# Mamba's gate on ScalarE and GpSimd: a copy out of PSUM and a multiplication, in place of one instruction of VectorE

## The chip, the cores and the metric

The kernel runs on all 8 cores of one Trainium2 chip, each core on its own batch element of 2048 tokens (the transformer part at the end is computed on the same 2048 tokens). The metric is the device time of the slowest core in microseconds (us). Before the change it is 2987.8 us, the median of three runs (2981.83 to 2992.01).

## The reference, cut to what matters

One layer is Mamba, then a feed-forward block, attention and the feed-forward block again, each behind a LayerNorm and added to x. The change touches the last lines of Mamba:

```python
xz = x @ in_proj_w
xb, zb = jnp.split(xz, 2, axis=-1)
xb = silu(conv(xb) + conv_b)
zb = silu(zb)
dt = softplus(dt @ dt_proj_w + dt_proj_b)
decay = exp(dt[..., None] * A)                    # 16 states per channel
inp = dt[..., None] * Bm[:, :, None, :] * xb[..., None]
h = dc * h + ic                                   # over 2048 time steps
y = einsum('bdn,bn->bd', h, c)
y = y + xb * D
out = y * zb @ out_proj_w                         # y * zb is the gate
```

## The kernel before, in words

Mamba has 2048 inner channels, which are 16 blocks of 128 partitions, and 2048 tokens, which are NQ = 4 quarters of TQ = 512. A **step** s is one block of one quarter, c = s % 16 the block and q = s // 16 the quarter: NSTEP = 64 steps. A step handles 16 states in 8 **pairs** P = 8s + p, p = 0 to 7. All engines walk over the same 512 pairs, each in its own instruction stream, and meet by semaphores.

Per pair: ScalarE computes two decays, exp(dt * A), 128x512 float32 (`decay`); TensorE forms the inputs of the pair in PSUM (`inp`, eight small matmuls); VectorE runs two scans over time, h = dc * h + ic (`scan`, L1495). Per two pairs: GpSimd saves the last column of h (`hc`, L966) and multiplies four states by C in one instruction of 2048 elements per partition (L971); TensorE sums these products into the PSUM bank `C.py` (`sum_y`, L1188), after a matmul pair that puts xb * D there at the start of a step (L1183).

Per step there are further: GpSimd's v = dt * xb for the next step (`v`, L956), TensorE's transposition of it (`v_transpose`, L1151), ScalarE's copy of the transposed v (`v_copy`, L1341), softplus for dt (L1334), the silu of z (L1304) and of xb (L1312), and the projections and convolution on TensorE. `decay`, softplus and silu take tables of their own on ScalarE, so each step has three table loads.

The **gate** (`gate`, L1505 on VectorE) reads `C.py` and the silu of z from the ring `C.yz` and writes the product back into the ring. `C.py` is one bank, so the next step's `sum_y` may start only when the gate has read it: it waits for `ve_yz`. The gate of step s-1 stands behind pair p = 3 of step s on VectorE; on TensorE the first `sum_y` of step s stands at p = 4, ahead of `v_transpose(s + 1)`.

The order around the pairs is made ahead of time by `MambaPlan.walk`: for each pair it fills three lists `side[P, 0..2]`, and every engine goes through the same lists and takes from them what is its own. ScalarE's loop over the pairs is:

```python
        if P + 2 < NPAIR:
            decay(P + 2)
        side(M.side[P, 0])
        side(M.side[P, 1])
        if p == 4 and s + 1 < NSTEP:
            v_copy(s + 1)
        side(M.side[P, 2])
```

GpSimd's loop issues its cast DMA of the step at p = 1 (steps 7 to 38 and 40 to 47, and a few early ones), `hc` at p = 1, 3, 5, 7, and then the three lists; `v(s + 1)` is in the list of p = 0. After the last pair the list `M.outro` holds the last gate, the last output projection and the normalisation of x for the feed-forward block.

The semaphores by which the loops hold each other: `scan` waits for `pe_inp`, `act_exp` and, over a ring of four, `gp_hc`; `decay(P + 2)` waits for `ve_scan` of P - 1, a ring of four; `sum_y` waits for `gp_hc` and, at the start of a step, `ve_yz`; `v_copy` waits for `pe_vt`.

Of the kernel before, what the change touches and what calls it, by code (L numbers as in the profile page):

```python
# [6 lines left out]
F32 = mybir.dt.float32  # L7
# [3 lines left out]
ALU = mybir.AluOpType  # L11
# [9 lines left out]
TQ = 512  # L21
# [32 lines left out]
    "act_sq", "act_mean", "act_rstd", "act_apc", "act_xbp", "act_z", "act_xb",  # L54
    "act_dtraw", "act_bcr", "act_dt", "act_vT", "act_exp",

    "ve_var", "ve_sub", "ve_xn", "ve_cd", "ve_bt", "ve_dg", "ve_add",
    "ve_scan", "ve_dd", "ve_yz",

    "gp_wi", "gp_v", "gp_cy", "gp_hc",  # L60

# [37 lines left out]
class Chip:  # L99
# [106 lines left out]
    def mamba_buffers(self):  # L206
# [35 lines left out]
        self.dtraw = [al([128, TQ], BF16) for _ in range(2)]  # L242
        al([128, 96], F32)
        self.sqb = [al([128, TQ], BF16) for _ in range(2)]
# [52 lines left out]
class MambaPlan:  # L297
# [221 lines left out]
    def walk(self):  # L519
# [17 lines left out]
        for s in range(NSTEP):  # L537
# [9 lines left out]
            for p in range(8):  # L547
# [7 lines left out]
                if p == 3 and s >= 1 and s - 1 not in self.z_done:  # L555
                    self.flush_silus()
                self.now = self.side[P, 1]
                self.flush_adds(P)
                if p == 4 and s + 1 < NSTEP:
# [373 lines left out]
def gp_mamba(gp, C, M):  # L933
    d, S = C.dram, C.sem

    def side(items):
        for it in items:
            if it[0] == "ld_wi" and M.ip[it[1:]] < 16:
                n = M.ip[it[1:]]
                f = n % 3 + 1  # L940
                gp.wait_ge(f"m_wi{n % 3}", 16 * (n // 3 + 1))
                gp.wait_ge("pe_ip", n - 2)
                gp.wait_ge(f"m_ws{n % 3}", 16 * (n // 3))
                gp.e.tensor_copy(
                    out=flat(C.wi[n % 3]).rearrange("p (a b) -> p a b", a=2),
                    in_=C.stage[f]).then_inc(S["gp_wi"], 1)
                if n == 12:
                    cast_in(4)
            elif it[0] == "v":
                v(it[1])  # L950

    def v(s):
        gp.wait_ge("act_dt", s + 1)
        gp.wait_ge("act_xb", s + 1)
        gp.wait_ge("pe_vt", s)
        gp.e.tensor_tensor(out=C.vv, in0=C.dtt[s % 2], in1=C.xbs[s % NXB],  # L956
                           op=ALU.mult).then_inc(S["gp_v"], 1)

    def hc(J):
# [59 lines left out]
def pe_mamba(pe, C, M):  # L1019
# [104 lines left out]
    def out_proj(kind, q, m):  # L1124
        n = 8 * q + m
        name = ("o", q, m)
        pe.wait_ge(f"m_wo{n % 2}", 16 * (n // 2 + 1))
        pe.wait_ge("ve_yz", 16 * q + 16)
        lo = 0 if kind == "o0" else 8
# [42 lines left out]
    def sum_y(J):  # L1172
        s, j = divmod(J, 4)
        if j == 0:
# [5 lines left out]
            pe.wait_ge("act_xb", s + 1)  # L1180
            pe.wait_ge("ve_yz", s)
            for w in range(2):
# [32 lines left out]
def act_mamba(act, C, M):  # L1215
    S = C.sem

    def side(items):
        for it in items:
            kind = it[0]  # L1220
            if kind == "st":
                statistics(*it[1:])
            elif kind == "rs":
                root(it[1])
# [13 lines left out]
    def statistics(q, k):  # L1238
# [14 lines left out]
        if k < 7:  # L1253
# [4 lines left out]
        act.e.activation(out=C.mean[q > NQ], in_=C.work(M.bank["sta", q]),  # L1258
                         func=AF.Copy).then_inc(S["act_mean"], 1)

    def root(q):
# [110 lines left out]
def ve_mamba(ve, C, M):  # L1372
    S = C.sem

    def side(items):
        for it in items:
# [7 lines left out]
            elif kind == "ld_cd" and it[1] < 16:  # L1384
                diagonal_c(it[1])
            elif kind == "bt":
                b_diagonals(it[1])
            elif kind == "add":
                residual(*it[1:])
            elif kind == "yz":  # L1390
                gate(it[1])

# [108 lines left out]

    def gate(s):
        ve.wait_ge("pe_sum", 4 * s + 4)
        ve.wait_ge("act_z", s + 1)
        ve.e.tensor_tensor(out=C.yz[s % NYZ], in0=C.py, in1=C.yz[s % NYZ],  # L1505
                           op=ALU.mult).then_inc(S["ve_yz"], 1)

    ve.wait_ge("m_id", 16)
# [17 lines left out]
    for P in range(NPAIR):  # L1526
# [4 lines left out]
        side(M.side[P, 0])  # L1531
        if p == 3 and s >= 1:
            gate(s - 1)
        side(M.side[P, 1])
# [242 lines left out]
def sp_ffn(sp, C, f):  # L1777
# [18 lines left out]
    def magnitude(n):  # L1796
# [6 lines left out]
        if n < 4:  # L1803
            sp.wait_ge("pe_inp", NPAIR)
            sp.wait_ge("ve_yz", NSTEP)
            if n > 1:
# [655 lines left out]
```

## Time and profile before

| | before |
|---|---|
| median of three runs | 2987.8 us |
| the profiled execution, its own time | 2982.72 us |
| its span (slowest core, core 4) | 2980.8 us |
| spans of the eight cores | 2955.4 to 2980.8 us |
| Mamba's loop over the steps | about 125 to 1563 us of the span |
| VectorE (DVE) busy | 1876.8 us, 63% |
| ScalarE (ACT) busy | 1788.5 us, 60% |
| GpSimd (POOL) busy | 1382.3 us, 46% |
| TensorE (PE) busy | 2429.1 us, 81% |

The profile page cuts the span into 40 slices of 74.5 us. In slices 3 to 20, Mamba, VectorE shows 7 to 9 tenths and mostly 9, ScalarE 6 to 9, GpSimd 5 to 9, TensorE 5 to 8. Behind them, in the feed-forward blocks and attention, VectorE and GpSimd are nearly idle and TensorE shows 9. The shares of the whole span are therefore no guide; what counts is the loop over the steps. In the rows below, an idle time in brackets or behind a bar is the time the engine stood still before the instruction, with what ended it.

### The profile page before, as it was taken

What the parts mean: (1) busy time and instruction counts of PE and PEld (TensorE: products, weight loads), DVE (VectorE), ACT (ScalarE), POOL (GpSimd) and SP (SyncE); (2) the same over time, 40 slices, a digit from 0 to 9 for tenths busy, and PEclk for the clock granted to TensorE, in tenths of its full rate; (3) what the DMA queues carried; (4) which work ended last, traced back from release to release, by engine and by line L of the source; (5) the groups of instructions that cost most, each with busy time, mean ns of one, the idle gap of its engine ahead of it and who ended that gap; (6) DMA issues with size and microseconds to landing.
All of it is one profiled execution on the core that took longest, in us unless ns stands there. A gap on an engine that the chain in (4) does not pass through costs nothing.

```text
span 2980.8 us, 48150 instructions; the slowest of 8 cores (2955.4 to 2980.8 us)
## 1 busy us (share of the span) xinstructions
PE 2429.1 (81%) x16340; PEld 1134.7 (38%) x16340; DVE 1876.8 (63%) x1903; ACT 1788.5 (60%) x2520; POOL 1382.3 (46%) x716
## 2 busy tenths in 40 slices
PE   6655887788877887776667999899878887999999
PEld 2222332233322333332223444344556663444444
DVE  3476999899989999999984643420367673301001
ACT  3465997689876887778762643653243433644643
POOL 2455997689976998888771100100171134100000
PEclk8767998899988999898878999999999997999999
DMA  6645333453344455230115676132101122222234
GB/s 187 155 102 87 82 90 100 119 131 89 71 113 132 109 110 116 65 125 14 47 58 194 187 228 180 57 126 76 39 16 37 30 57 66 64 77 76 78 92 145
DMA packets 129422, 292.35 MB, mean 98 GB/s; under 512 B 16576, under 2 KB 25216, under 8 KB 126736
## 3 DMA queue, kind: packets, MB, share of 16 engines
q1 hardware_dynamic: 125152, 254.37, 28.3%
q0 software_dynamic: 4032, 34.90, 7.6%
q8 instruction: 138, 2.26, 0.3%
q14 instruction: 100, 0.82, 0.1%
HBM read 295.74 MB, written 57.90 MB: 119 GB/s over the span
## 4 chain that ended last, share of the span: by engine, by line
PE 53%; DVE 16%; ACT 14%; issue 11%; DMA 4%; SPq 0%; DVEq 0%; POOL 0%; ACTq 0%; POOLq 0%
PE ps L1998 15%; PE ps L2015 15%; DVE X L1495 11%; ACT AR L1350 8%; PE ps L2077 5%; PE ps L1080 4%; PE ps L1188 3%; PE ps L1164 2%; PE ps L2149 2%; ACT L1350 1%; PE ps L1065 1%; DMA AR<-ip_bf 1%; ACT L1334 1%; DVE AR L1505 1%; PE ps L1094 1%
## 5 line engine op out<-in xcount | busy, mean ns | idle before, releaser
L1495 DVE TENSOR_TENSOR_SCAN X<-AR,ps 128x512 bf16<-128x512 f32 x1024 | 1201.0, 1243 | 80.8 <-PE ps L1164 69.1
L971 POOL TENSOR_TENSOR AR<-X 128x2048 bf16<-128x2048 bf16 x256 | 1040.4, 4064 | 56.4 <-DVE X L1495 56.3
L1350 ACT ACTIVATE AR<-AR 128x512 f32<-128x512 f32 x1024 | 652.4, 711 | 17.1 <-DVE X L1495 16.3
L1998 PE MATMUL ps<-AR 128*128 128x512 bf16 x2048 | 458.1, 387 | 9.1 <-ACT AR L1859 9.1
L1164 PE MATMUL ps<-AR 64*128 64x128 bf16 x4096 | 216.5, 229 | 289.1 <-DVE X L1495 275.5
L2015 PE MATMUL ps<-AR 128*128 128x512 bf16 x2048 | 444.3, 380 | 6.0 <-ACT AR L1859 6.0
L1960 DVE TENSOR_TENSOR X<-AR,X 128x512 f32<-128x512 f32 x64 | 43.4, 692 | 515.6 <-ACT AR L1900 515.2
L1859 ACT ACTIVATE AR<-AR 128x1024 bf16<-128x1024 bf16 x256 | 258.9, 1047 | 145.6 <-DMA AR<-w1c 79.0
L1080 PE MATMUL ps<-X,AR 128*128 128x512 bf16 x1024 | 279.5, 421 | 49.1 <-DMA AR<-ip_bf 23.3
L1188 PE MATMUL ps<-AR 128*128 128x512 bf16 x1024 | 306.8, 428 | 5.7 <-POOL AR L971 5.7
L1164 PEld LDWEIGHTS ps<-AR 64*128 64x128 bf16 x4096 | 131.1, 98 | 473.4 <-issue 473.2
L1998 PEld LDWEIGHTS ps<-AR 128*128 128x128 bf16 x2048 | 203.6, 100 | 265.6 <-issue 34.6
L1622 POOL TENSOR_TENSOR AR<-X 128x512 f32<-128x512 f32 x10 | 12.6, 1263 | 621.9 <-DVE X L1960 381.6
L2015 PEld LDWEIGHTS ps<-AR 128*128 128x128 bf16 x2048 | 200.7, 98 | 249.0 <-issue 8.6
L1882 ACT ACTIVATE AR<-ps,AR 128x1024 bf16<-128x1024 f32 x128 | 153.8, 1203 | 151.7 <-PE ps L1998 148.9
L2077 PE MATMUL ps<-AR 128*128 128x256 bf16 x1536 | 189.5, 285 | 28.6 <-DVE AR L2257 10.1
L1080 PEld LDWEIGHTS ps<-X,AR 128*128 128x128 bf16 x1024 | 104.6, 107 | 200.0 <-issue 111.0
L1900 ACT ACTIVATE AR<-ps,AR 128x512 f32<-128x512 f32 x64 | 46.2, 773 | 220.7 <-PE ps L2015 212.6
L2077 PEld LDWEIGHTS ps<-AR 128*128 128x128 bf16 x1536 | 153.1, 102 | 57.7 <-issue 33.1
L1341 ACT ACTIVATE AR<-ps 128x512 bf16<-128x512 bf16 x64 | 38.2, 597 | 182.9 <-PE ps L1151 182.9
L1188 PEld LDWEIGHTS ps<-AR 128*128 128x128 bf16 x1024 | 91.1, 105 | 125.9 <-issue 50.7
L1134 PE MATMUL ps<-AR 128*128 128x512 bf16 x512 | 124.5, 392 | 4.4 <-DMA AR<-op_bf 3.3
(142 smaller groups left out, 2494.7 us busy)
## 6 DMA issues: line engine op xcount, KB each, us to landing
AR<-w SPq DMA_DIRECT2D x64, 512.0 KB, 5.4
AR<-w1c SPq DMA_DIRECT2D x128, 256.0 KB, 2.7
AR<-w2c SPq DMA_DIRECT2D x128, 256.0 KB, 4.2
AR<-ip_bf SPq DMA_DIRECT2D x112, 256.0 KB, 4.1
AR<-x_fm SPq DMA_DIRECT2D x80, 256.0 KB, 4.9
AR<-op_bf SPq DMA_DIRECT2D x32, 512.0 KB, 5.1
AR<-cdg SPq DMA_DIRECT2D x48, 256.0 KB, 3.6
X<-ip_pk SPq DMA_DIRECT2D x16, 512.0 KB, 5.9
```

Source lines behind the costliest of these rows:

```text
L971: gp.e.tensor_tensor(out=flat(C.hc[J % 2]).rearrange("p (k e) -> p k e", k=2), in0=C.hh[J % 4], in1=C.cbc[q % 2][:, 2 * j:2 * j + 2, :], o ...
L1080: f = pe.e.matmul(b, C.wi[n % 3][:, k, :], C.xn[q % 2][k], start=(k == 0), stop=(k == 7))
L1134: f = pe.e.matmul(b, C.wo[n % 2][:, k, :], C.yz[(16 * q + k) % NYZ], start=(k == 0), stop=(k == 15))
L1164: f = pe.e.matmul(C.bank(2 * (P % 2) + h)[:, tb * 128:tb * 128 + 128], C.vT[s % 2][64 * h:64 * h + 64, tb * 128:tb * 128 + 128], C.dg[q % ...
L1188: f = pe.e.matmul(C.py, C.ident[:], C.hc[J % 2][:, n, :], start=False, stop=(j == 3 and n == 3))
L1350: act.e.activation(out=C.dec[P % 4][:, n, :], in_=C.dtt[s % 2], func=AF.Exp, scale=C.av[:, c, 2 * p + n:2 * p + n + 1]).then_inc(S["act_ex ...
L1495: f = ve.e.tensor_tensor_scan(out=C.hh[J % 4][:, P % 2, n * TQ:(n + 1) * TQ], data0=C.dec[P % 4][:, n, :], data1=b[:, :, n], initial=0.0 i ...
L1859: act.e.sign(out=w, in_=w).then_inc(S["act_sign"], 1)
L1882: act.e.activation(out=C.hact[:, m, :], in_=C.pair(2 * ((40 * (hx % 2) + m) % 3)), func=AF.Gelu, scale=C.al1_t[:, m:m + 1], bias=C.b1_t[:, ...
L1998: i = pe.e.matmul(pairs[m][:, ch * 512:ch * 512 + 512], C.wu[n % NW][:, k, :], xn[ch][:, k, :], start=(k == 0), stop=(k == 7))
L2015: i = pe.e.matmul(b[:, ch * 512:ch * 512 + 512], C.wu[n % NW][:, k, :], C.hact[:, kk, ch * 512:ch * 512 + 512], start=(kk == 0), stop=(kk ...
L2077: f = pe.e.matmul(b[:, 0:256], C.wts[i][:, j, k * 128:k * 128 + 128], C.xu(w)[:, k, :], start=(k == 0), stop=(k == 7))
```

## The change

VectorE no longer has the gate. ScalarE's `sum_out(s)` copies the bank `C.py` to a float32 buffer `C.yt` in SBUF (128x512), and GpSimd's `gate(s)` multiplies `C.yt` by the silu of z and writes the ring. `C.yt` is a single buffer. `sum_y` of the next step now waits for the copy (`act_y`), the output projection and the later loads for `gp_yz`. Both new instructions stand in the list `side[P, 1]` of p = 4, at the front.

```diff
-        al([128, 96], F32)
+        self.yt = al([128, TQ], F32)
...
                 self.now = self.side[P, 1]
+                if p == 4 and s >= 1:
+                    self.now.append(("yz", s - 1))
                 self.flush_adds(P)
...
+    def gate(s):
+        gp.wait_ge("act_y", s + 1)
+        gp.wait_ge("act_z", s + 1)
+        gp.e.tensor_tensor(out=C.yz[s % NYZ], in0=C.yt, in1=C.yz[s % NYZ],
+                           op=ALU.mult).then_inc(S["gp_yz"], 1)
...
-        pe.wait_ge("ve_yz", 16 * q + 16)
+        pe.wait_ge("gp_yz", 16 * q + 16)
...
-            pe.wait_ge("ve_yz", s)
+            pe.wait_ge("act_y", s)
...
+    def sum_out(s):
+        act.wait_ge("pe_sum", 4 * s + 4)
+        act.wait_ge("gp_yz", s)
+        act.e.activation(out=C.yt, in_=C.py,
+                         func=AF.Copy).then_inc(S["act_y"], 1)
...
-    def gate(s):
-        ve.wait_ge("pe_sum", 4 * s + 4)
-        ve.wait_ge("act_z", s + 1)
-        ve.e.tensor_tensor(out=C.yz[s % NYZ], in0=C.py, in1=C.yz[s % NYZ],
-                           op=ALU.mult).then_inc(S["ve_yz"], 1)
...
         scan(P)
         side(M.side[P, 0])
-        if p == 3 and s >= 1:
-            gate(s - 1)
         side(M.side[P, 1])
...
-            sp.wait_ge("ve_yz", NSTEP)
+            sp.wait_ge("gp_yz", NSTEP)
```

On ScalarE one cycle of a step in the second quarter, from one copy of the transposed v (L1341) to the next, stands like this in the program before. L1350 are the decays, L1304, L1312 and L1334 the silus and the softplus, L1287 to L1293 the input of the convolution.

```order
L1341 ACTIVATE AR<-ps 128x512
L1350 ACTIVATE AR<-AR 128x512 x6
L1304 ACTIVATE AR<-ps 128x512
L1312 ACTIVATE AR<-ps,AR 128x512 x2
L1334 ACTIVATE AR<-ps,AR 128x512
L1350 ACTIVATE AR<-AR 128x512 x2
L1287 ACTIVATE AR<-AR 128x3
L1290 ACTIVATE AR<-ps 128x512
L1293 ACTIVATE AR<-ps 128x3
L1350 ACTIVATE AR<-AR 128x512 x8
L1341 ACTIVATE AR<-ps 128x512
```

The same cycle in the changed program, where the copy of the transposed v is L1359, the decays L1368, and the new copy out of `C.py` L1276:

```order
L1359 ACTIVATE AR<-ps 128x512
L1368 ACTIVATE AR<-AR 128x512 x6
L1322 ACTIVATE AR<-ps 128x512
L1330 ACTIVATE AR<-ps,AR 128x512 x2
L1352 ACTIVATE AR<-ps,AR 128x512
L1368 ACTIVATE AR<-AR 128x512 x2
L1305 ACTIVATE AR<-AR 128x3
L1308 ACTIVATE AR<-ps 128x512
L1311 ACTIVATE AR<-ps 128x3
L1368 ACTIVATE AR<-AR 128x512 x8
L1276 ACTIVATE AR<-ps 128x512
L1359 ACTIVATE AR<-ps 128x512
```

One instruction more, directly between the last decay and the copy of the transposed v; nothing else has moved. On GpSimd a step of the second quarter before, from v (L956) through the cast DMA to two of the four products with C (L971):

```order
L956 TENSOR_TENSOR AR<-AR 128x512
L86 DMA w1c<-w1pk 16x16384
L966 CAST AR<-X 128x4
L971 TENSOR_TENSOR AR<-X 128x2048
L966 CAST AR<-X 128x4
L971 TENSOR_TENSOR AR<-X 128x2048
L966 CAST AR<-X 128x4
L971 TENSOR_TENSOR AR<-X 128x2048
```

and in the changed program, where v is L960, the products L981 and the gate L966:

```order
L960 TENSOR_TENSOR AR<-AR 128x512
L86 DMA w1c<-w1pk 16x16384
L976 CAST AR<-X 128x4
L981 TENSOR_TENSOR AR<-X 128x2048
L976 CAST AR<-X 128x4
L981 TENSOR_TENSOR AR<-X 128x2048
L966 TENSOR_TENSOR AR<-AR 128x512
L976 CAST AR<-X 128x4
L981 TENSOR_TENSOR AR<-X 128x2048
```

The gate stands between the second and the third product of the step.

## Rows read from the trace of the kernel before

**Rows 1.** Groups of instructions: busy us, mean ns of one | idle before it <-releasers

```profile
L1495 DVE TENSOR_TENSOR_SCAN X<-AR,ps 128x512 bf16<-128x512 f32 x1024 | 1201.0, 1243 | 80.8 <-PE ps L1164 69.1 <-ACT AR L1350 11.4 <-POOL AR L971 0.3
...
L1505 DVE TENSOR_TENSOR AR<-ps,AR 128x512 bf16<-128x512 f32 x64 | 42.6, 666 | 6.4 <-PE ps L1188 6.4
...
L1341 ACT ACTIVATE AR<-ps 128x512 bf16<-128x512 bf16 x64 | 38.2, 597 | 182.9 <-PE ps L1151 182.9
```

**Rows 2.** Timeline of VectorE, second quarter: start us, us, instruction

```profile
661.23 0.66 DVE L1505 TENSOR_TENSOR AR<-ps,AR 128x512 bf16<-128x512 f32 x1
661.81 18.84 DVE L1495 TENSOR_TENSOR_SCAN X<-AR,ps 128x512 bf16<-128x512 f32 x16
680.57 0.66 DVE L1505 TENSOR_TENSOR AR<-ps,AR 128x512 bf16<-128x512 f32 x1
```

**Rows 3.** Stretches between gates: us, busy us of PE, PEld, DVE, ACT, POOL, clock

```profile
311.70:462.88 151.18, 128.37 (x1008) 55.62 (x1008) 150.20 (x145) 141.34 (x228) 146.75 (x81) 0.99 0.35 85
641.89:816.88 174.99, 143.64 (x1132) 62.65 (x1131) 174.17 (x154) 159.18 (x255) 164.84 (x91) 0.99 0.36 82
995.99:1174.83 178.84, 148.81 (x1132) 63.92 (x1131) 174.51 (x154) 159.62 (x255) 164.71 (x90) 0.95 0.46 94
462.88:641.89 179.01, 131.42 (x901) 54.70 (x901) 163.03 (x149) 122.81 (x184) 129.58 (x71) 0.87 0.46 127
...
1174.83:1562.94 388.11, 268.16 (x1924) 110.08 (x1924) 362.62 (x313) 279.97 (x400) 308.32 (x96) 0.85 0.22 67
```

**Rows 4.** The gate (L1505) alone in these stretches: DVE busy us (number of gates)

```profile
311.70:462.88 151.18, 5.33 (x8) 0.99 0.35 85
641.89:816.88 174.99, 5.95 (x9) 0.99 0.36 82
995.99:1174.83 178.84, 6.00 (x9) 0.95 0.46 94
...
1174.83:1562.90 388.07, 12.00 (x18) 0.85 0.22 67
```

**Rows 5.** Timeline of ScalarE, the same step as rows 2

```profile
657.16 5.00 ACT L1350 ACTIVATE AR<-AR 128x512 f32<-128x512 f32 x8
663.99 0.60 ACT L1341 ACTIVATE AR<-ps 128x512 bf16<-128x512 bf16 x1 [1.84 <-PE ps L1151]
...
674.17 1.33 ACT L1350 ACTIVATE AR<-AR 128x512 f32<-128x512 f32 x2
```

**Rows 6.** Timeline of ScalarE elsewhere: a copy of a PSUM bank to float32

```profile
878.06 0.60 ACT L1258 ACTIVATE AR<-ps 128x512 f32<-128x512 f32 x1 [1.16 <-PE ps L1067]
```

**Rows 7.** Timeline of TensorE, the same step as rows 2

```profile
662.04 0.59 PE L1183 MATMUL ps<-AR 128*128 128x512 bf16 x2 [0.18 <-DVE AR L1505]
...
663.42 0.41 PE L1151 MATMUL ps<-AR 128*64 128x128 bf16 x8
```

**Rows 8.** Timeline of GpSimd, the step of rows 2

```profile
656.30 1.16 POOL L956 TENSOR_TENSOR AR<-AR 128x512 bf16<-128x512 f32 x1
657.39 0.54 POOL L86 DMA_DIRECT2D w1c<-w1pk  x1
657.94 0.20 POOL L966 CAST AR<-X 128x4 f32<-128x4 bf16 x1
...
662.10 0.18 POOL L966 CAST AR<-X 128x4 f32<-128x4 bf16 x1
```

**Rows 9.** Timeline of VectorE at the end of the loop: the last gate

```profile
1562.94 0.69 DVE L1505 TENSOR_TENSOR AR<-ps,AR 128x512 bf16<-128x512 f32 x1 [6.44 <-PE ps L1188]
```

**Rows 10.** Two stretches of 20 us, columns as in rows 3

```profile
400.00:420.00 20.00, 14.71 (x129) 6.63 (x128) 20.00 (x20) 18.57 (x29) 19.61 (x11) 1.00 0.35 88
1400.00:1420.00 20.00, 12.48 (x100) 5.32 (x99) 19.18 (x18) 15.63 (x22) 17.06 (x6) 0.84 0.06 17
```

**Rows 11.** Timeline of a step in the fourth quarter, at the lower clock

```profile
1396.71 0.66 DVE L1505 TENSOR_TENSOR AR<-ps,AR 128x512 bf16<-128x512 f32 x1
...
1400.91 0.60 ACT L1341 ACTIVATE AR<-ps 128x512 bf16<-128x512 bf16 x1 [3.10 <-PE ps L1151]
```

More of the change, by code:

```diff
@@ L54 @@
     "act_sq", "act_mean", "act_rstd", "act_apc", "act_xbp", "act_z", "act_xb",
-    "act_dtraw", "act_bcr", "act_dt", "act_vT", "act_exp",
+    "act_dtraw", "act_bcr", "act_dt", "act_vT", "act_exp", "act_y",
     "ve_var", "ve_sub", "ve_xn", "ve_cd", "ve_bt", "ve_dg", "ve_add",
-    "ve_scan", "ve_dd", "ve_yz",
-    "gp_wi", "gp_v", "gp_cy", "gp_hc",
+    "ve_scan", "ve_dd",
+    "gp_wi", "gp_v", "gp_cy", "gp_hc", "gp_yz",
     "gp_lsum", "act_lsq", "pe_lsq", "pe_lmn", "ve_lst", "act_lrs",
@@ L950, in side @@
                 v(it[1])
+            elif it[0] == "yz":
+                gate(it[1])
     def v(s):
@@ L1222, in side @@
                 statistics(*it[1:])
+            elif kind == "yz":
+                sum_out(it[1])
             elif kind == "rs":
@@ L1389, in side @@
                 residual(*it[1:])
-            elif kind == "yz":
-                gate(it[1])
     def variance(q):
```

## The prediction, made before the changed kernel ran

> **What bounds the kernel now.** I read the page's slices first (VectorE at nine tenths through Mamba), then the groups of instructions, then the timeline of one step, engine by engine. In the groups [rows 1] the scans of VectorE come first: 1024 of them, 1201.0 us, and only 80.8 us of idle time before them in a loop of some 1440 us. The timeline shows what that means [rows 2]: sixteen scans without a gap in 18.84 us, a gate, sixteen scans again. From gate to gate it is 680.57 - 661.23 = 19.34 us. VectorE is the bound there.
>
> The busy times between gates [rows 3] tell which engines stand close behind. I divide them by the gates [rows 4]. First stretch, 8 steps: 18.90 us each, ScalarE busy 17.67, GpSimd 18.34. Second, 9 steps: 19.44, ScalarE 17.69, GpSimd 18.32. Third, 9 steps: 19.87, ScalarE 17.74, GpSimd 18.30. So in these 26 steps (those that also compute the next quarter's convolution) three engines are within 2.2 us of each other, and a saving of VectorE meets the next bound quickly. In the others there is room on ScalarE: in the last stretch, 18 steps, it is busy 15.55 of 21.56 us.
>
> **What the change removes.** 64 gates of 0.67 us [rows 1]. On VectorE an instruction starts a little before the one ahead has ended, so a gate is worth less than its duration. Fifteen starts of scans and one whole scan fill 18.84 us, thus sixteen starts take (18.84 - 1.24) / 15 x 16 = 18.77 us, and a step without its gate would be 19.34 - 18.77 = 0.57 us shorter [rows 1, 2]. Over 64 steps that is 36.5 us, the upper bound of the gain.
>
> **What it adds to GpSimd.** A multiplication of the same form as v (bf16 from a float32 and a bf16 operand, all in SBUF): 1.16 us, of which 657.39 - 656.30 = 1.09 us take up the engine [rows 8]. A step of GpSimd, without its waits, is 1.09 (v) + 0.55 (the cast DMA) + 4 x 4.16 (last column and product, from 657.94 to 662.10) = 18.28 us; with the gate 19.37 us, and 18.82 us in a step without a DMA. Against VectorE's 18.77 us that is a new bound, but one that ScalarE hides, as follows. The gate also stands between the second and third product; those behind it come 1.09 us later, at a place where GpSimd otherwise waits for a scan, so TensorE's sums wait for it little.
>
> **What it adds to ScalarE.** The copy: the nearest row is a copy of a bank to float32, 0.60 us [rows 6]. I count no table load for it, since the copy of the transposed v, also a Copy, has its decays right in front of it and behind it. The bounds for this operation are 0.52 us (back to back) and 0.60; I take 0.60, as a wait follows.
>
> The position costs more than the copy. Now the stream is: last decay, copy out of `C.py`, copy of the transposed v. That last one waits for v_transpose on TensorE, which stands behind the first sum of the step, which waits for `C.py` to be free. Until now VectorE freed the bank while ScalarE was still at its decays: the gate ended at 661.89, TensorE began at 662.04 and transposed at 663.42, and ScalarE, through with its decays at 662.16, waited 1.84 us and went on at 663.99 [rows 2, 5, 7]. From bank free to the copy of v it is 663.99 - 661.89 = 2.10 us. This wait was ScalarE's spare time; all its waits at this place sum to 182.9 us [rows 1]. With the change nobody frees the bank but ScalarE itself, so it must stand still for the whole 2.10 us after its own copy, in every step. Its cycle is then the busy time plus 0.60 - 0.08 (overlap of the neighbours) + 2.10 = busy + 2.62 us:
>
> first stretch 17.67 + 2.62 = 20.29 against 18.90: +1.39 x 8 = 11.1 us;
> second 20.31 against 19.44: +0.87 x 9 = 7.8 us;
> third 20.36 against 19.87: +0.49 x 9 = 4.4 us.
>
> That is 23.3 us more. ScalarE may be a little late before VectorE notices: the first decay for p = 2 starts at 674.17 and ends some 0.7 us later, and its scan is due 12 starts behind 661.81, at 675.9, so about 1.0 us is spare [rows 2, 5]. It is used up once in each of the three stretches: 20.3 us are left. GpSimd's 19.37 us stays below 20.3 and costs nothing beside it. What is queued behind the waiting copy on ScalarE are the decays for p = 7 and beyond, and VectorE waits for them; TensorE's inputs for p = 6 come late too, in the same 1.4 us.
>
> **The other 38 steps.** In the last stretch 15.55 + 2.62 = 18.2 us lies under VectorE's 21.56 - 0.57, so 18 x 0.57 = 10.3 us are saved. For the last gate see below. In the remaining 19 intervals (64 less 26, 18 and the last) VectorE is not alone: in the fourth row of rows 3 it is idle 16 of 179 us, while the output projection, the statistics and DMAs are waited for. The bounds are nothing and 0.57 each; I take half, 5.4 us. Together 15.7 us saved.
>
> **The tail.** The last gate runs alone, after 6.44 us of waiting for the sum [rows 9], and the output projection waits for it. Now a copy (0.60), a handover (0.15, as from 661.89 to 662.04 in rows 7) and a multiplication (1.16) replace 0.69 us: +1.2 us.
>
> **Sum:** 20.3 - 15.7 + 1.2 = +5.8 us on the profiled execution's 2982.7 us, which is 5.1 us below the median of the runs. Added to the median: 2987.8 + 5.8 = 2993.6, so 2994 us. The measurement of this kernel can tell about 0.3%, or 9 us, from no change, so the forecast lies in the upper part of "the same".
>
> **Rivals.**
> 1. *The engine that was the bound is relieved, and that decides.* If ScalarE reaches the copy early enough (because its decays are not really late at that point), the 2.10 us overlap with what it used to wait for, and each step gains 0.57 us: -36.5 + 1.2 = -35 us, 2952 us. For it: VectorE is the bound in rows 2, and 182.9 us of ScalarE's waiting. Against it: in rows 5 ScalarE arrives 0.27 us after the gate's end, not before. The Trainium skill, "Perfetto Trace Analysis", section "Optimizing Scalar/DVE Operations", says that where VectorE is saturated, moving some of its work to ScalarE or even GpSimd may make sense; by that advice this case would be the result. The trace has VectorE saturated as the page supposes, but it also shows the other two at 17.7 and 18.3 of 19.4 us.
> 2. *GpSimd becomes the bound and ScalarE does not.* Then steps with a DMA take 19.37 us: the first stretch gets 0.5 x 8 = 4 us longer, the second and third stay (-0.1 to -0.5), the other 37 give back their 15.7 us: about -13 us, 2975 us. For it: 18.28 us busy in rows 8. Against it: the chain on ScalarE is longer in every step.
> 3. *TensorE's clock falls* (slower). In the steady steps the granted clock is 1.00 (2.4 GHz throughout) at 14.71 us busy of 20, and 0.84 where TensorE is busy 12.48 of 20 and waits longer at a time [rows 10]. A step of 20.3 us with 15 us of matmuls has longer gaps, right at the wait for the bank. At the lower level (1.2 GHz) bank free to copy of v is 1400.91 - 1397.37 = 3.54 us [rows 11]: 1.44 us more in each of 26 steps, 37 us, 3031 us. It decides as soon as the wait comes at the lower level in most of these steps. The Trainium skill, "TensorE: Matmul & The Clock Gate", section "HAM oscillation — how this bites in real kernels", describes kernels that fall back again and again because they wait between short groups of matmuls; rows 10 agree that the stretch with more waiting has the lower clock. By that rule the time would be rival 3's.
>
> **How the numbers follow.** Forecast 0.62, rival 1 0.13, rival 2 0.08, rival 3 0.13, the rest, a copy that costs more than a Copy does elsewhere above all, 0.04. The forecast's own range is 2980 to 3008 us: the 19 doubtful steps give 0 to 11 us, ScalarE's lateness may be swallowed by rings (down to half of the 20 us) or the decay ring may add as much again. Of its 0.62, slower takes 0.27 (above 2997), the same 0.34, faster 0.01. Rival 2 counts 0.05 faster and 0.03 the same. Faster: 0.13 + 0.05 + 0.01 = 0.19. Slower: 0.27 + 0.13 + 0.04 = 0.44, rounded to leave the same 0.37. The range 2964 to 3026 leaves out most of rival 1 and the upper part of rival 3.
>
> **What would show it.** Right: on ScalarE the copy of the transposed v waits about 2.1 us in every step of the three stretches and never less than 2.0; gate to gate there (now by ScalarE's copies) is 20.2 to 20.4 us; VectorE shows new idle time before scans, ended by TensorE's inputs or by decays, some 1.4 us per step; GpSimd's gate takes 1.16 us; the fourth quarter is shorter by 10 us. Wrong: steps of 18.8 us (rival 1), 19.4 us with GpSimd without gaps (rival 2), a clock clearly below 0.99 in the first two stretches (rival 3). If the 19 mixed steps lose time, the halved saving was the wrong term.

## The result, and the profile after

The changed kernel takes 3015.6 us, the median on record; the kernel before took 2985.4 us beside it. The four executions that are compared took 3012.2 to 3017.6 us, and a fifth, in which four of the cores ran at a lower granted clock (0.85), took 3177.5 us and is left out. The ratio is 1.0097, with a 95% interval of 1.0075 to 1.0119: slower by about 30 us. The forecast was 2994 us, with a range of 2964 to 3026 us. Slower had the largest chance, and the time lies inside the range, but it is some 20 us above the forecast, and several of its terms missed.

The profiled execution took 3017.6 us, its slowest core has a span of 3016.0 us. The top of its page and the groups that answer to [rows 1], with the new gate (L966), the new copy (L1276), and TensorE's first matmul of a step's sum, which waits for the copy (L1193):

```profile
span 3016.0 us, 48344 instructions; the slowest of 8 cores (2985.6 to 3016.0 us)
...
PE 2433.3 (81%) x16340; PEld 1135.3 (38%) x16340; DVE 1850.9 (61%) x1839; ACT 1818.3 (60%) x2584; POOL 1449.2 (48%) x780
...
L1511 DVE TENSOR_TENSOR_SCAN X<-AR,ps 128x512 bf16<-128x512 f32 x1024 | 1200.6, 1242 | 129.6 <-PE ps L1174 111.1 <-ACT AR L1368 17.4 <-POOL AR L981 0.3
L966 POOL TENSOR_TENSOR AR<-AR 128x512 bf16<-128x512 f32 x64 | 74.1, 1158 | 3.0 <-ACT AR L1276 3.0
L1193 PE MATMUL ps<-AR 128*128 128x512 bf16 x128 | 45.2, 440 | 49.1 <-ACT AR L1276 49.1
L1359 ACT ACTIVATE AR<-ps 128x512 bf16<-128x512 bf16 x64 | 38.2, 597 | 177.3 <-PE ps L1161 177.3
L1276 ACT ACTIVATE AR<-ps 128x512 f32<-128x512 f32 x64 | 37.0, 578 | 14.2 <-PE ps L1198 14.2
```

VectorE is busy 26 us less, and stands still 129.6 us before its scans where it was 80.8 us. Most of that is ended by TensorE's inputs. The new idle time exceeds the work removed.

One step of the second quarter on ScalarE (core 0), to be read against [rows 5]: start, duration, instruction, and in brackets the idle time before it.

```profile
717.71 0.60 ACT L1359 ACTIVATE AR<-ps 128x512 bf16<-128x512 bf16 x1 [2.10 <-PE ps L1161]
...
730.22 5.00 ACT L1368 ACTIVATE AR<-AR 128x512 f32<-128x512 f32 x8
735.12 0.59 ACT L1276 ACTIVATE AR<-ps 128x512 f32<-128x512 f32 x1
737.80 0.60 ACT L1359 ACTIVATE AR<-ps 128x512 bf16<-128x512 bf16 x1 [2.10 <-PE ps L1161]
```

The copy frees the bank at 735.71, and the next instruction of ScalarE starts 2.10 us later. What happens in these 2.10 us stands in TensorE's timeline, as in [rows 7]:

```profile
735.85 0.59 PE L1193 MATMUL ps<-AR 128*128 128x512 bf16 x2 [1.16 <-ACT AR L1276]
...
737.23 0.41 PE L1161 MATMUL ps<-AR 128*64 128x128 bf16 x8
```

TensorE waits for the bank, puts in xb * D, adds the first products, and then transposes v. ScalarE stands still all the while, as the prediction's working had it. VectorE feels the same wait a step earlier, behind the copy of v at 717.71: it stands still 1.87 us before the scan at 719.97, then has 24 scans without a gap, and stands still again for 1.59 us at 749.79. The first 19 of these scans:

```profile
719.97 22.37 DVE L1511 TENSOR_TENSOR_SCAN X<-AR,ps 128x512 bf16<-128x512 f32 x19 [1.87 <-PE ps L1174]
```

The stretches of the steady steps, from one copy of the transposed v to the tenth after it (second and third quarter), and the middle of the first quarter's stretch; columns as in [rows 3]:

```profile
632.44:839.67 207.23, 166.73 (x1272) 71.67 (x1271) 189.86 (x163) 180.75 (x293) 194.40 (x111) 0.96 0.35 84
998.19:1205.74 207.55, 166.41 (x1272) 71.47 (x1271) 189.85 (x163) 180.63 (x293) 193.69 (x110) 0.96 0.52 98
...
320.00:475.00 155.00, 121.69 (x916) 52.18 (x917) 139.45 (x125) 129.98 (x210) 139.80 (x80) 0.94 0.30 74
```

VectorE was busy in 174.17 of 174.99 us [rows 3], now in 189.86 of 207.23: no engine is without gaps any more. A step there is 20.72 us, of which ScalarE is busy 18.08 and idle 2.65. The granted clock is 0.94 in the first stretch and 0.96 in the second, where [rows 3] show 0.99; in the third it is 0.96, against 0.95 before.

For all that follows I use one yardstick: the time from one copy of the transposed v to another, mean of the eight cores of a kernel's profiled execution, with the copies numbered by their step. It is worked out from the starts of that line. From the last copy of v to the end of the span it is 1451.5 us before and 1451.2 us after. The whole difference lies in the loop.

| copies of v | before | after | difference |
|---|---|---|---|
| 0 to 6 | 154.7 | 152.3 | -2.4 |
| 6 to 15 (steady) | 177.3 | 197.4 | +20.1 |
| 15 to 21 | 158.6 | 157.0 | -1.6 |
| 21 to 31 (steady) | 196.0 | 206.8 | +10.8 |
| 31 to 37 | 159.2 | 159.1 | -0.1 |
| 37 to 47 (steady) | 196.7 | 206.5 | +9.8 |
| 47 to 63 | 351.8 | 350.3 | -1.5 |
| all | 1394.2 | 1429.4 | +35.2 |

### The profile page after: what moved, and what is told of

It reads as the page before. It is cut to its first block, busy times and chain, and to the rows that moved or that the text cites. A ratio compares the mean times of both kernels' runs of the same rounds, so it can differ in the third digit from the quotient of the medians.

```text
span 3016.0 us, 48344 instructions; the slowest of 8 cores (2985.6 to 3016.0 us)
## 1 busy us (share of the span) xinstructions
PE 2433.3 (81%) x16340; PEld 1135.3 (38%) x16340; DVE 1850.9 (61%) x1839; ACT 1818.3 (60%) x2584; POOL 1449.2 (48%) x780
## 3 DMA queue, kind: packets, MB, share of 16 engines
q8 instruction: 138, 2.26, 0.3%
## 4 chain that ended last, share of the span: by engine, by line
PE 52%; ACT 18%; issue 11%; DVE 11%; DMA 6%; SPq 1%; POOL 1%; ACTq 0%; DVEq 0%; POOLq 0%
PE ps L2006 15%; PE ps L2023 14%; ACT AR L1368 11%; DVE X L1511 7%; PE ps L2085 5%; PE ps L1090 3%; PE ps L1198 3%; PE ps L2157 2%; PE ps L1144 1%; PE ps L1174 1%; ACT L1368 1%; PE ps L1104 1%; PE ps L1075 1%; ACT L1352 1%; PE ps L1193 1%
## 5 line engine op out<-in xcount | busy, mean ns | idle before, releaser
L1511 DVE TENSOR_TENSOR_SCAN X<-AR,ps 128x512 bf16<-128x512 f32 x1024 | 1200.6, 1242 | 129.6 <-PE ps L1174 111.1
L981 POOL TENSOR_TENSOR AR<-X 128x2048 bf16<-128x2048 bf16 x256 | 1040.6, 4065 | 38.7 <-DVE X L1511 37.6
L1368 ACT ACTIVATE AR<-AR 128x512 f32<-128x512 f32 x1024 | 651.9, 711 | 15.3 <-DVE X L1511 14.4
L2023 PE MATMUL ps<-AR 128*128 128x512 bf16 x2048 | 445.8, 381 | 10.3 <-ACT AR L1867 10.3
L1359 ACT ACTIVATE AR<-ps 128x512 bf16<-128x512 bf16 x64 | 38.2, 597 | 177.3 <-PE ps L1161 177.3
```

The lines of the kernel that those rows point to most:

```text
L981: gp.e.tensor_tensor(out=flat(C.hc[J % 2]).rearrange("p (k e) -> p k e", k=2), in0=C.hh[J % 4], in1=C.cbc[q % 2][:, 2 * j:2 * j + 2, :], o ...
L1368: act.e.activation(out=C.dec[P % 4][:, n, :], in_=C.dtt[s % 2], func=AF.Exp, scale=C.av[:, c, 2 * p + n:2 * p + n + 1]).then_inc(S["act_ex ...
L1511: f = ve.e.tensor_tensor_scan(out=C.hh[J % 4][:, P % 2, n * TQ:(n + 1) * TQ], data0=C.dec[P % 4][:, n, :], data1=b[:, :, n], initial=0.0 i ...
L2023: i = pe.e.matmul(b[:, ch * 512:ch * 512 + 512], C.wu[n % NW][:, k, :], C.hact[:, kk, ch * 512:ch * 512 + 512], start=(kk == 0), stop=(kk ...
```

## The experiments

The theory: ScalarE's copy frees the bank and then ScalarE must wait out TensorE's 2.10 us, whatever GpSimd does. Against it stood these: GpSimd's extra 1.09 us per step is the bound; VectorE's relief is worth nothing anyway; and, in the new trace, a slow instruction of VectorE in the first quarter. In the expectations these are theory 1 (ScalarE's wait), theory 2 (GpSimd) and theory 3 (the slow instruction). Those of e1 to e4 were written before any of the four ran.

**e1: the copy one pair earlier.** The item `yc` is ScalarE's copy (`sum_out`), `yz` is now GpSimd's gate alone. The wait for the bank then lies beside two more decays.

```diff
                 self.now = self.side[P, 1]
+                if p == 3 and s >= 1:
+                    self.now.append(("yc", s - 1))
                 if p == 4 and s >= 1:
```

> The changed kernel with ScalarE's copy out of C.py one pair earlier (in the list of p = 3, so that the two decays for p = 6 stand between it and the copy of the transposed v). Theory 1 (ScalarE stands still for the 2.10 us from the freed bank to the transposed v): the wait before the copy of v falls from 2.10 to 0.8-0.9 us in the steps of the second and third quarter, these steps fall from 20.1-20.7 us to about 19.4 us (GpSimd's sum), some 25 us less than the changed kernel: about 2990 us, 1.002 of before. Theory 2 (GpSimd's added multiplication sets the time): steps stay above 20 us and the kernel stays within 5 us of the changed one, 3013 us. Theory 3 (VectorE's instructions with two SBUF operands wait for GpSimd): steps get shorter but the 7 to 14 us in the first quarter remain.

Measured: 1.0022 [0.9996, 1.0049] against the kernel before; loop 1402.6 us, 27 less than the changed kernel. ScalarE in the same place as above (core 6):

```profile
738.08 0.58 ACT L1278 ACTIVATE AR<-ps 128x512 f32<-128x512 f32 x1
738.55 1.32 ACT L1370 ACTIVATE AR<-AR 128x512 f32<-128x512 f32 x2
740.83 0.60 ACT L1361 ACTIVATE AR<-ps 128x512 bf16<-128x512 bf16 x1 [0.95 <-PE ps L1163]
```

Two decays lie in the wait, 0.95 us of it is left, and copies 21 to 31 take 195.6 us, as before the change (196.0), though ScalarE still makes the copy and GpSimd the gate. So the position costs the 11 us there. It also bares the next bound: GpSimd stood still 1.3 us in such a step of the changed kernel (mean of the eight cores) and stands still 0.25 us in e1, whose median step there is 19.50 us, near the 19.37 us of the prediction. Copies 6 to 15, however, still take 194.7 us. In that quarter something else is at work.

**e2: ScalarE's part alone.** VectorE keeps the gate, ScalarE copies the bank behind it without use, and the next sum waits for that copy.

```diff
                 self.now = self.side[P, 1]
+                if p == 4 and s >= 1:
+                    self.now.append(("yc", s - 1))
...
             pe.wait_ge("ve_yz", s)
+            pe.wait_ge("act_y", s)
...
+    def sum_out(s):
+        act.wait_ge("ve_yz", s + 1)
```

> The kernel before with ScalarE's part alone: VectorE keeps its gate and GpSimd gets nothing, but ScalarE copies C.py behind the gate at p = 4 (to a buffer that nobody reads) and the sum of the next step waits for that copy. Theory 1: the steady steps take 20.1 to 20.7 us as in the changed kernel, the statistics steps of the fourth quarter too, and nothing is saved on VectorE: +30 to +40 us, about 3020 us, 1.011. Theory 2: the copy is hidden, 0 to +5 us. Theory 3: the diagonals on VectorE stay at 0.40 us each, and the time is that of theory 1 without the 7 to 14 us.

Measured: 1.0145 [1.0103, 1.0187], loop 1437.1 us, +42.9.

```profile
737.38 0.59 ACT L1269 ACTIVATE AR<-ps 128x512 f32<-128x512 f32 x1
740.07 0.60 ACT L1352 ACTIVATE AR<-ps 128x512 bf16<-128x512 bf16 x1 [2.10 <-PE ps L1153]
```

The wait is the same 2.10 us (core 7), and the median steps of the three steady stretches are those of the changed kernel to 0.02 us: 20.71, 20.57 and 20.56 us here, 20.72, 20.57 and 20.54 us there. Neither GpSimd's multiplication nor VectorE's relief changes a steady step; this part alone sets it.

**e3: GpSimd's part alone.** VectorE keeps the gate; GpSimd does a multiplication of 1.154 us at the gate's new place, on constants, which nobody waits for.

```diff
+                if p == 4 and s >= 1:
+                    self.now.append(("yg", s - 1))
...
+            elif it[0] == "yg":
+                extra(it[1])
```

> The kernel before with GpSimd's part alone: a multiplication of the same kinds (128x512, bf16 from float32 and bf16, constants as operands, result not used) stands at p = 4 on GpSimd. Theory 1: only GpSimd's own sum counts, so steps of the first quarter go from 18.7 to 19.4 us and those of the second and third stay at 19.4: +5 to +8 us. Theory 2: +25 to +35 us. Theory 3: on top of theory 1 one or two diagonals of the first quarter take 4 to 7 us in place of 0.40: +12 to +22 us, about 3002 us, 1.006.

Measured: 1.0095 [1.0054, 1.0135], loop 1423.3 us, +29.1: as much slower as the changed kernel. But none of it is in copies 21 to 31 or 37 to 47 (195.9 and 196.8 us). It lies in copies 6 to 15, 198.4 us, and before them. In part this is GpSimd's own sum, as theory 2 has it: the median step of copies 6 to 15 is 19.59 us, 18.72 us before. That is some 8 us in nine steps; the larger part is something else, and the view of one line shows it (durations in ns: least, median, most). It is the diagonal that VectorE makes once in each step of the first quarter; here are the kernel before, the changed one and e3, in this order, each on its slowest core:

```profile
L1452 DVE TENSOR_TENSOR AR<-AR x16: 394/401/1375, 122.3 to 481.1; 128x256 bf16<-128x256 bf16 x16
```

```profile
L1468 DVE TENSOR_TENSOR AR<-AR x16: 395/400/7124, 118.3 to 490.2; 128x256 bf16<-128x256 bf16 x16
```

```profile
L1465 DVE TENSOR_TENSOR AR<-AR x16: 394/478/6549, 123.5 to 508.0; 128x256 bf16<-128x256 bf16 x16
```

A product of 256 elements per partition that takes 0.40 us otherwise took 7.12 us once. In the changed kernel's timeline of both engines (core 0) stands what ran beside it:

```profile
370.03 4.04 POOL L981 TENSOR_TENSOR AR<-X 128x2048 bf16<-128x2048 bf16 x1
372.49 7.12 DVE L1468 TENSOR_TENSOR AR<-AR 128x256 bf16<-128x256 bf16 x1
374.18 4.04 POOL L981 TENSOR_TENSOR AR<-X 128x2048 bf16<-128x2048 bf16 x1
378.18 1.14 POOL L960 TENSOR_TENSOR AR<-AR 128x512 bf16<-128x512 f32 x1
```

VectorE's instruction starts while GpSimd is in a product, GpSimd goes on to the next product and to v without a gap, and VectorE's ends at 379.61, when GpSimd has ended v (379.32). The scans take 1.24 us inside GpSimd's products and outside them, and the old gate 0.67 us inside them. In the kernel before most diagonals started behind GpSimd's product or less than 0.05 us ahead of its end and took 0.40 us, and the one that started 0.32 us ahead of it took 0.61 us: they were spared by their phase, not by a wait. Summed over the 16 diagonals a core spends 7.6 us on them before, 17.2 us after (mean; 14.1 to 21.5), 22 to 34 us in e1, 27 to 38 in e3, and 7.4 to 7.8 in e2, which leaves GpSimd alone. That is the theory that e5 to e12 test. The Trainium skill, "GPSIMD Engine Reference", section "1. Specifications", says that GpSimd shares its SBUF interfaces with VectorE and that they contend when VectorE has an instruction with two SBUF inputs. The trace agrees: the diagonal is such an instruction, and it takes 0.40 or 7.12 us.

**e4: no gate at all.** The gate is left out; all that waited for it waits for the sum or for z.

```diff
             pe.wait_ge("act_xb", s + 1)
-            pe.wait_ge("ve_yz", s)
+            pe.wait_ge("pe_sum", 4 * s)
...
-        if p == 3 and s >= 1:
-            gate(s - 1)
```

> The kernel before without the gate: the product with the silu of z is left out, on every engine, and the waits for it go to the sum itself. It measures what VectorE's 64 gates are worth. Theory 1, by 0.57 us for each gate where VectorE is the bound: -25 to -36 us, about 2955 us, 0.990. If the saving is that large, the changed kernel's added 30 us stand for about 60 us of new waits; if it is only -10 us or less, the gates were mostly hidden and the new waits are about 40 us. Theory 3: GpSimd is later relative to VectorE here as well, so some diagonals of the first quarter may take 4 us or more.

Measured: 0.9893 [0.9869, 0.9916], loop 1369.1 us, -25.1.

```profile
639.96 60.27 DVE L1493 TENSOR_TENSOR_SCAN X<-AR,ps 128x512 bf16<-128x512 f32 x51
```

Fifty-one scans without a gap; the median steady step of the second quarter is 18.95 us. So VectorE's relief is worth some 25 us if nothing is put in its place, where the prediction's upper bound was 36.5 us. The three parts alone sum to 42.9 + 29.1 - 25.1 = +47 us, against 35.2 together. One reason is seen: with ScalarE slower, fewer diagonals fall into GpSimd's runs (32 us on them in e3, 17 us in the changed kernel).

**e5: the kernel before, its diagonals one pair later**, which puts them into GpSimd's product without touching the gate.

```diff
-        if p == 0 and s < 16:
+        if p == 1 and s < 16:
             diagonal_d(s)
```

> The kernel before, with nothing changed but the place of the 16 diagonals of the first quarter on VectorE (L1452, 0.40 us each): behind the scans of pair 0 in place of behind those of pair 7, that is at a time at which GpSimd's product is running. Theory 3 (a VectorE instruction with two SBUF operands waits for GpSimd's running instructions): the 16 take 2 to 8 us each in place of 0.40, together 40 to 100 us, and the kernel is slower by nearly that, 1.01 to 1.03 of before. Theories 1 and 2 have no reason for a change: 1.000.

Measured: 1.0115 [1.0056, 1.0173], from two executions (3012.9 and 3029.1 us), loop 1423.2 us, +29.0.

```profile
L1452 DVE TENSOR_TENSOR AR<-AR x16: 414/2536/2542, 128.8 to 506.4; 128x256 bf16<-128x256 bf16 x16
```

Eleven or twelve of a core's sixteen diagonals now take 2.54 us, 31 to 33 us in all. They start 2.26 us ahead of the end of GpSimd's product and end 0.28 us behind it. The same instruction, moved in time and nothing more, costs the kernel before as much as the whole change does.

**e6, e7, e8: the diagonals on ScalarE at p = 0**, in the kernel before, in the changed one and in e1. ScalarE makes them as two Copies of the identity with a scale per partition, 128x128 each. This should have taken the collision away. The first place below is ScalarE's loop, the second VectorE's.

```diff
+        if p == 0 and s < 16:
+            diagonal_d(s)
...
-        if p == 0 and s < 16:
-            diagonal_d(s)
         scan(P)
```

> The kernel before with these 16 diagonals made on ScalarE, by two copies of the identity with a scale per partition (L1452 is gone from VectorE). A control: VectorE saves at most 16 x 0.3 = 5 us, ScalarE gets 16 x 0.5 = 8 us more, which its waits for the transposed v take up in part. All theories: -4 to +5 us, 1.000.

> The changed kernel with the diagonals on ScalarE. Theory 3: the 7 to 14 us which one or two diagonals cost in the first quarter go, and ScalarE, which is the bound there, takes 16 x 0.5 = 8 us more; so -6 to +2 us against the changed kernel, 1.008 of before, and the steps of the first quarter are all 20.5 to 21.3 us, none above 22 but where a DMA is waited for. Theory 1: the second and third quarter stay at 20.1 to 20.7 us.

> The copy out of C.py at p = 3 (as in e1) and the diagonals on ScalarE. Theories 1 and 3 together: e1 without its 20 to 26 us of prolonged diagonals. Its loop then takes about 1380 us in place of 1394 before: -10 to -15 us, 2974 us, 0.996 of before. Theory 2 (GpSimd's added load sets the time): no gain over e1, 1.002.

Measured: 1.0157 [1.0129, 1.0185], 1.0257 [1.0206, 1.0308] and 1.0138 [1.0116, 1.0160]; loops 1441.0, 1465.2 and 1437.0 us. The control itself, e6, is 47 us slower than the kernel before, so the three say nothing on the collision. Part of what holds e6 up is seen at the projection's matmuls and on VectorE behind them, and in the waits of that line (core 3):

```profile
343.36 3.57 PE L1081 MATMUL ps<-X,AR 128*128 128x512 bf16 x8 [3.56 <-DMA AR<-ip_bf]
...
347.65 2.33 DVE L1498 TENSOR_TENSOR_SCAN X<-AR,ps 128x512 bf16<-128x512 f32 x2 [3.69 <-PE ps L1165]
...
  DMA AR<-ip_bf: 24.2, 9
```

Each diagonal is stored by SyncE's queue, in order, ahead of the next weights (`ip_bf`). ScalarE makes it behind the decays for p = 2 and so later than VectorE did; the store waits, and with it the load. TensorE waited nine times, 24.2 us. The mean of the eight cores is 24.8 us in e6 and 9.8 us in the kernel before, so these waits account directly for 15 of the 47 us; how the rest follows from them is not shown. A step that is moved drags what its queue has behind it.

**e9, e10, e11: the diagonals on ScalarE at p = 4, for the next step**, in the kernel before, in the changed one and in e1: early enough for the store.

```diff
+        if p == 4 and s + 1 < 16:
+            diagonal_d(s + 1)
         if p == 4 and s + 1 < NSTEP:
             v_copy(s + 1)
```

> As e6, but ScalarE makes the diagonal of the next step at p = 4, right ahead of the copy of the transposed v, where it stands still anyway, and three quarters of a step earlier than VectorE did. In e6 the diagonal came late, and the SP queue, which stores each diagonal ahead of the next weight loads, held those loads back. If that was the cause of e6's +1.6%: the first quarter returns to that of before, -5 to +4 us, 1.000. If ScalarE's 8 us of work were the cause: +20 us or more again.

> The changed kernel with the diagonals on ScalarE between its copy out of C.py and the copy of the transposed v, inside the 2.10 us. Theory 3: the first quarter loses its prolonged diagonals, 7 to 14 us on each core, and nothing is added: 1.006 to 1.008 of before in place of 1.0097. Theory 1: the second and third quarter do not change, 20.1 to 20.7 us a step. Otherwise, if the prolonged diagonals cost nothing in the changed kernel: 1.010.

> e1 (copy out of C.py at p = 3) with the diagonals on ScalarE at p = 4. Theories 1 and 3 together: e1's loop of 1403 us less the 20 to 26 us of prolonged diagonals, about 1380 us against 1394 before: -8 to -15 us, 2977 us, 0.996 of before. If ScalarE's 0.5 us more in each step of the first quarter is not hidden, 8 us of that go: 0.999.

Measured: e9 0.9981 [0.9948, 1.0014], loop 1387.5 us; the waits for the weights are down, to 8.0 us in the mean of the cores (core 2 here):

```profile
  DMA AR<-ip_bf: 9.4, 5
```

e10 has only two executions to compare, 3007.7 and 3011.7 us, against some 2988 us of the kernel before beside it, a ratio of about 1.007 without an interval; loop 1421.2 us. e11 0.9977 [0.9959, 0.9996], 2979.9 us, loop 1383.7 us. In e10 the diagonals stand in ScalarE's wait, which shrinks by what they take (core 2):

```profile
422.61 0.58 ACT L1277 ACTIVATE AR<-ps 128x512 f32<-128x512 f32 x1
423.09 0.40 ACT L1363 ACTIVATE AR<-AR 128x128 bf16<-128x128 bf16 x1
423.38 0.40 ACT L1365 ACTIVATE AR<-AR 128x128 bf16<-128x128 bf16 x1
425.30 0.60 ACT L1371 ACTIVATE AR<-ps 128x512 bf16<-128x512 bf16 x1 [1.52 <-PE ps L1162]
```

These three are the clean comparison, with no diagonal on VectorE in any of them:

| copies of v | e9 | e10 | e11 | e10 - e9 |
|---|---|---|---|---|
| 0 to 6 | 145.0 | 149.5 | 146.6 | +4.5 |
| 6 to 15 (steady) | 176.3 | 190.2 | 181.3 | +13.9 |
| 15 to 21 | 161.1 | 157.1 | 159.6 | -4.0 |
| 21 to 31 (steady) | 197.3 | 206.9 | 195.7 | +9.6 |
| 31 to 37 | 159.0 | 160.2 | 160.3 | +1.2 |
| 37 to 47 (steady) | 196.6 | 207.0 | 195.7 | +10.4 |
| 47 to 63 | 352.1 | 350.2 | 344.6 | -1.9 |
| all | 1387.5 | 1421.2 | 1383.7 | +33.7 |

The change costs 33.7 us without any slow diagonal, and with the copy one pair earlier its loop is 3.8 us shorter than e9's, which the whole times (0.9977 and 0.9981) don't tell apart. The position on ScalarE is the cause of the loss. e11 loses 5.0 us in copies 6 to 15 and gains 7.5 us in copies 47 to 63. Without diagonals on VectorE the changed kernel's loop is 8.2 us shorter (1429.4 - 1421.2), that of the kernel before 6.7 us (1394.2 - 1387.5). In copies 6 to 15, where the slow diagonals lie, it is 7.2 against 1.0 us; the slow diagonals cost some 6 us. In the total they are nearly balanced by a chance of the kernel before: on two of its cores, 0 and 4, copy 5 to 6 has one wait for a DMA (41.9 us for that step on core 4 where the median core needs 19.7).

**e12: a mixture.** e9's diagonals; the gates of steps 46 to 62 by ScalarE (one pair early) and GpSimd, the others and the last one by VectorE.

```diff
+def by_gp(s):
+    return s >= 46 and s < NSTEP - 1
...
+                if p == 3 and s >= 1 and by_gp(s - 1):
+                    self.now.append(("yc", s - 1))
-                if p == 4 and s >= 1:
+                if p == 4 and s >= 1 and by_gp(s - 1):
                     self.now.append(("yz", s - 1))
```

> A mix for speed: VectorE keeps the gate in steps whose ScalarE and GpSimd are nearly full; only the gates of blocks 46 to 62, which are due in the last quarter, go to ScalarE (copy at p = 3) and GpSimd; the last gate stays on VectorE; the diagonals are made on ScalarE at p = 4. From the stretches of e9 (first three quarters) and e11 (the last quarter, 7.5 us shorter than e9's): a loop of about 1380 us against e11's 1384 and 1394 before, and 1.2 us less behind it. About 2974 us, 0.996 of before; if the mix costs handovers of its own, as e11, 0.998.

Measured: 0.9934 [0.9908, 0.9960], 2970.0 us, loop 1376.4 us, 17.8 less than the kernel before: faster than the kernel before and than the changed one. 6.7 of these 17.8 us stand in e9 already, by the moved diagonals and the chance wait. Copies 47 to 63 take 344.5 us against 351.8 before and 352.1 in e9. The form of the change, with the copy one pair earlier, gains where ScalarE has room.

## Why the prediction was off

**Right, by the traces and e1, e2 and e10:** ScalarE's wait. 2.10 us was worked out for it and 2.10 measured, in every undisturbed steady step and never less. The loss is there and comes from there, VectorE's scans show it as new idle time (17.4 us in ten steps, where about 1.4 us per step was forecast), and GpSimd's gate takes 1.158 us (1.16 forecast). Rival 1 fell with e2 (VectorE relieved or not, the steady step is the same) and rival 2 with e3 (GpSimd's load alone leaves copies 21 to 31 at 195.9 us); what rival 2 had for the first stretch, GpSimd's sum above VectorE's, shows in e1 and e3, but not in the changed kernel, where ScalarE is slower still.

**Wrong in size: the three steady stretches.** +20.3 us was forecast, +40.7 us measured. The time lies above the forecast's own range of 2980 to 3008 us, and inside the wide range only by the room that this one leaves for rival 3; that it came in is owed to that room and not to the sum. Five things lie in the difference; they overlap in part, so they are not added up.
- *The count.* The forecast has 26 steady steps, the table 29 (9, 10 and 10). At the forecast's own 0.78 us a step that is 2.3 us.
- *"GpSimd's 19.37 us stays below 20.3 and costs nothing beside it"* was the step that failed outright. GpSimd's longer stay, and the shifted phase, made one or two diagonals per core slow: 9.6 us more of VectorE's time (17.2 - 7.6), some 6 us of the loop by e9 and e10. No term and no rival had it, since I asked only who waits for GpSimd by a semaphore.
- *The clock.* Rival 3 was taken for an alternative; it is a part. In about 4 of the 29 steady steps of a core the wait is 2.6 to 3.6 us, and the upper end is near the 3.54 us that rows 11 gave for the lower level. In the first stretch on core 0:

```profile
392.34 0.60 ACT L1359 ACTIVATE AR<-ps 128x512 bf16<-128x512 bf16 x1 [2.10 <-PE ps L1161]
413.91 0.60 ACT L1359 ACTIVATE AR<-ps 128x512 bf16<-128x512 bf16 x1 [3.59 <-PE ps L1161]
```

  The granted clock is 1.00 from 392 to 408 us there and 0.72 from 408 to 414 us, around the second wait. What these waits have over 2.10 us sums to 5.1 us per core (1.8, 1.8 and 1.5 in the three stretches); e2 has 5.6 us and e10 5.2. The granted clock of 0.94 and 0.96 in the first two stretches shows the sign that the prediction had named for rival 3. The other steps stayed at 2.10, so its 37 us did not come.
- *ScalarE's cycle as busy + 2.62.* The sum left out that ScalarE also waits at other places. In copies 21 to 31 a step takes 20.68 us (mean of the eight cores), where 20.31 was forecast: busy 18.08, 2.28 before the copy of v, and 0.32 before the silu of xb, the softplus and the convolution's input. In copies 6 to 15 these other waits are 1.55 us a step (0.73 before the change).
- *The third stretch's 19.87 us* were one core's. The mean of the eight cores is 196.7 / 10 = 19.67 us and the median step 19.34 us, as in the second stretch, which makes the loss larger.

**Wrong: the gain in the last stretch.** -10.3 us was forecast, -1.5 us measured (copies 47 to 63, 16 of the 18 steps). The mean of 15.55 + 2.62 = 18.2 us under VectorE's 21.0 hid two kinds of steps. At the lower clock the wait is 3.2 to 3.6 us and not 2.10; and in the steps with the statistics of the feed-forward block's norm (55 and 59, and the ones behind them) ScalarE has squares to make besides. The changed kernel first (core 0), an ordinary step and then step 59:

```profile
1447.41 0.60 ACT L1359 ACTIVATE AR<-ps 128x512 bf16<-128x512 bf16 x1 [3.33 <-PE ps L1161]
...
1467.20 0.60 ACT L1359 ACTIVATE AR<-ps 128x512 bf16<-128x512 bf16 x1 [3.59 <-PE ps L1161]
...
1483.68 1.32 ACT L1368 ACTIVATE AR<-AR 128x512 f32<-128x512 f32 x2
1484.91 0.57 ACT L1276 ACTIVATE AR<-ps 128x512 f32<-128x512 f32 x1
1488.71 0.60 ACT L1359 ACTIVATE AR<-ps 128x512 bf16<-128x512 bf16 x1 [3.23 <-PE ps L1161]
```

The same in the kernel before (core 4):

```profile
1421.23 0.60 ACT L1341 ACTIVATE AR<-ps 128x512 bf16<-128x512 bf16 x1 [4.60 <-PE ps L1151]
...
1441.51 0.60 ACT L1341 ACTIVATE AR<-ps 128x512 bf16<-128x512 bf16 x1 [4.56 <-PE ps L1151]
...
1461.43 0.60 ACT L1341 ACTIVATE AR<-ps 128x512 bf16<-128x512 bf16 x1 [2.12 <-PE ps L1151]
```

The ordinary step goes from 20.28 to 19.79 us: the 0.57 us are there, nearly. Step 59 goes from 19.92 to 21.51 us, since ScalarE had only 2.12 us of idle time in it and now needs 0.57 + 3.23. In the mean of the cores the four such steps lose 4.6 us, and the other twelve gain 6.0 us, or 0.5 us each.

**Wrong: half of 0.57 us in the 19 mixed steps.** -5.4 us was forecast. Copies 15 to 21 and 31 to 37 give -1.7 us; copies 0 to 6 give -2.4 us, of which -4.7 us is the chance wait of the kernel before, so that about +2.3 us is the change's. In e10 against e9 these three stretches sum to +1.8 us. The prediction had named this as the term to blame if those steps lost time; nothing is gained there.

**The tail:** +1.2 us was forecast. At its place it came, a little larger: TensorE waits 2.49 us for the gate before the last output projection, where it waited 1.01 us. In the time from the last copy of v to the end it does not show (1451.2 against 1451.5 us).

Term by term: 40.7 - 1.5 - 4.1 (the mixed steps with the chance) = 35.1 us of loop, against 20.3 - 10.3 - 5.4 = 4.6 us. Between the slowest cores (0 now, 4 before) the loop differs by 29.8 us (1435.8 and 1406.0), as the chance wait fell on core 4. How often a lowered clock follows from the new gaps, and how often from a slow diagonal, isn't settled: e2 has none of the latter and as many long waits (4.4 per core against 3.9), which speaks for the gaps.

## What to carry to other kernels

When a hand-over moves to another engine, ask what that engine does next: if its next instruction needs the chain that the hand-over starts, the engine pays the whole length of the chain, here 2.10 us in every step. One pair of independent work between the two left 0.95 us of waiting and took the loss away in the steady steps (e1, e11). Work out the spare time step by step and not for the mean of a stretch: the steps with least of it decide, and a move may be right in only one part of the loop (e12). And when one wait is taken away, ask which engine stands next: here GpSimd, at 19.5 us a step (e1, e11).

## What the hardware showed beyond expectation

The diagonal, an elementwise instruction of VectorE on two SBUF operands, ends 0.28 us behind GpSimd's product if it starts well inside it: 0.40 us became 2.54 us (e5). In the changed kernel it waited for more than that product, for the next one and for v as well, and took 7.12 us. GpSimd went on without a gap in e5 too, so what makes the wait last past the first product stays open. It is not the diagonal alone: behind the loop of the changed kernel, one of the eight multiplications of the norm (L1446, 128x512, 0.69 us) starts inside GpSimd's last product on every core and takes 4.35 us; before the change none took more than 0.69 us. No semaphore shows the wait, the engine counts as busy, and phase decides: started 0.03 us ahead of the product's end the diagonal took 0.40 us, 0.99 us ahead of it 6.5 us (e3). The median of a group hides it; the largest duration of a line tells it. The 1024 scans, which read one operand from PSUM, kept their 1.24 us beside the same products; whether that operand is the reason, no run tells.
